# Four-block hybrid network, fp32: the turns between images of both attentions reordered, and the output-bias add moved from GpSimd to VectorE

## The diff under test

- `columns`, `columns_low` and their semaphores go by tile of 128 tokens instead of by image of 256. In the second attention this is 4 activations of 128 columns for each tile in place of 4 of 256 for the image.
- From the second image on, both transposes of a turn use bank 6, one after the other; bank 7 is left to the projection. The second transpose stands behind the first half of the projection, and the projection no longer waits for the columns' evictions. On ScalarE the first tile's columns stand ahead of the exponentials of unit 1 instead of behind.
- At the start of each attention, the second image's statistics and norms move from behind the first image's value evictions to between its query evictions and maxima.
- For later images both norms stand in unit 6, ahead of its maxima; before, one stood in unit 5 and one in unit 6, behind them.
- GpSimd's two additions of the output bias per image go; VectorE makes them in units 3 and 4 (`bias`).
- In the last image, the statistics for the next layer's norm are spread one tile each over units 2 to 7; before, six tiles stood in unit 2.

```diff
@@ -341,7 +341,6 @@
         UNITS = HEADS // 2
-        BOTH = slice(6, 8)
         def score_banks(n):
@@ -517,18 +516,10 @@
             def attention(l):
                 s = att
-                dst = R if l == 2 else HR
-                row = OB if l == 2 else VB
-                pool.wait_ge(ld_a2 if l == 2 else ld_rows3, 64 if l == 2 else 32)
                 for img in range(B):
                     b = img + B * AT[l]
                     for t in range(2):
                         roots(s, 2 * b + t + 1, t, twice=l == 3)
-                    for t in range(2):
-
-                        pool.wait_ge(s["xn"], HEAD + 2 * b + t + 1)
-                        at = dst[:, 2 * img + t, :]
-                        nc.gpsimd.tensor_tensor(at, at, row[:, :], ALU.add).then_inc(s["d"], 1)
                     if l == 2 and img == 1:
                         low_weights(12, 16)
@@ -704,6 +695,10 @@
                 b0 = B * AT[l]
                 low, per = split["l"], 4 if l == 2 else 1
                 columns_out, b_out = ("xf", b0) if l == 3 else ("xl", 0)
+
+                def bank_read(b, t):
+
+                    pe.wait_ge(s[columns_out], HEAD + 2 * (b - b_out) + t + 1)
                 if causal_:
                     pe.wait_ge(made, 4)
@@ -797,15 +792,12 @@
                         else:
                             pe.wait_ge(s["cl"], HEAD + NG * b)
                             pe.wait_ge(low, HEAD + 16 * AT[l] + 4 * per)
-                            if after:
-                                pe.wait_ge(s[columns_out], HEAD + b - b_out + 2)
-                            else:
-                                pe.wait_ge(s["ve"], HEAD + 2 * b + 2)
+                            pe.wait_ge(s["ve"], HEAD + 2 * b + 2)
                         project(b - 1, n, 7)
                     if n >= 2 and after:
                         c = 2 * (b + 1)
                         if n == 2:
-                            pe.wait_ge(s["xl"], HEAD + b + 2)
+                            pe.wait_ge(s["xl"], HEAD + c + 2)
                             if before:
                                 pe.wait_ge(s["res"], HEAD + 2 * b)
                             maps(b + 1, "q", 0, 7)
@@ -830,7 +822,7 @@
                 if l == 2:
                     pe.wait_ge(tok_a, NT // 2)
                     pe.wait_ge(tok_d, NT // 2)
-                pe.wait_ge(s["xl"], HEAD + b0 + 1)
+                pe.wait_ge(s["xl"], HEAD + 2 * b0 + 2)
                 pe.wait_ge(low, HEAD + 16 * AT[l] + per)
                 maps(b0, "q", 0, 4)
                 pe.wait_ge(low, HEAD + 16 * AT[l] + 2 * per)
@@ -843,27 +835,30 @@
                 values(b0, 0, 4)
                 values(b0, 1, 5)
                 for b in range(b0, b0 + B):
+                    after = b < b0 + B - 1
                     for n in range(UNITS):
-                        if n == 0 and b0 < b < b0 + B - 1:
+                        if n == 0 and after and b > b0:
+
                             pe.wait_ge(s["cn"], HEAD + NG * b)
                             rows_flip(b + 1, 0, 6)
-                            pe.wait_ge(s["ve"], HEAD + 2 * b + 2)
-                            rows_flip(b + 1, 1, 7)
                         flips(b, n)
                         if n + 2 < UNITS:
                             scores(b, n + 2)
-                        elif b < b0 + B - 1:
+                        elif after:
                             scores(b + 1, n + 2 - UNITS)
+                        if n % 2:
+                            if n == 1 and after:
+                                bank_read(b + 1, 1)
+                            sums_flip(b, n // 2)
+                        beside(b, n)
+                        if n == 0 and after and b > b0:
+                            bank_read(b + 1, 0)
+                            rows_flip(b + 1, 1, 6)
                         if n == 0 and b == b0:
                             pe.wait_ge(s["qe"], HEAD + 2 * b + 2)
                             rows_flip(b + 1, 0, 6)
                             pe.wait_ge(s["ke"], HEAD + 2 * b + 2)
                             rows_flip(b + 1, 1, 7)
-                        if n % 2:
-                            if n == 1 and b < b0 + B - 1:
-                                pe.wait_ge(s[columns_out], HEAD + b - b_out + 2)
-                            sums_flip(b, n // 2)
-                        beside(b, n)
                         if n % 2:
                             mixes(b, n // 2)
                 b = b0 + B - 1
@@ -1077,22 +1072,18 @@
                 xnh, cth = A["xn"][0], A["ctx"][0]
                 b0 = B * AT[l]
-                def columns(b, banks):
-                    act.wait_ge(s["tp"], HEAD + 2 * b + 2)
-                    src = PS[:, banks, :].rearrange("p t (k n) -> p k t n", k=KC)
-                    if l == 2:
-                        for t in range(2):
-                            ins = nc.scalar.activation(xnh[:, :, P * t:P * t + P], src[:, :, t, :], ACT.Copy)
-                        ins.then_inc(s["xh"], 1)
-                    else:
+                def columns(b, t, bank):
+                    act.wait_ge(s["tp"], HEAD + 2 * b + t + 1)
+                    q, src = slice(P * t, P * t + P), chunks(PS[:, bank, :])
+                    if l == 3:
                         if b > b0:
-                            act.wait_ge(s["xl"], HEAD + b)
+                            act.wait_ge(s["xl"], HEAD + 2 * b)
                         for k in range(KC):
-                            ins = nc.scalar.activation(A["xf"][:, k, :].rearrange("p (t n) -> p t n", t=2), src[:, k, :, :],
-                                                       ACT.Identity, scale=small("ln1s", k), bias=small("ln1b", k))
+                            ins = nc.scalar.activation(A["xf"][:, k, q], src[:, k, :], ACT.Identity, scale=small("ln1s", k), bias=small("ln1b", k))
                         ins.then_inc(s["xf"], 1)
-                        act.wait_ge(s["xf"], HEAD + b - b0 + 1)
-                        nc.scalar.activation(xnh.rearrange("p k n -> p (k n)"), A["xf"].rearrange("p k n -> p (k n)"), ACT.Copy).then_inc(s["xh"], 1)
+                        act.wait_ge(s["xf"], HEAD + 2 * (b - b0) + t + 1)
+                        src = A["xf"][:, :, q]
+                    nc.scalar.activation(xnh[:, :, q], src, ACT.Copy).then_inc(s["xh"], 1)
                 def keys_out(b, i, bank):
                     _, dst, _ = A["keep"][b % 2]
@@ -1124,7 +1115,8 @@
                         act.wait_ge(s["y"], HEAD + 2 * b)
                     nc.scalar.activation(cth[:, g, :], A["full"][g % 2], ACT.Copy).then_inc(s["ch"], 1)
-                columns(b0, slice(0, 2))
+                columns(b0, 0, 0)
+                columns(b0, 1, 1)
                 if l == 3:
                     act.wait_ge(ld_a3[1], 32)
@@ -1137,14 +1129,18 @@
                     after = b < b0 + B - 1
                     for n in range(UNITS):
+                        if n == 0 and b > b0:
+                            context_high(b - 1, NG - 1)
+                        if n == 0 and after:
+                            columns(b + 1, 0, 6)
+                        if n == 0 and b == b0:
+                            columns(b + 1, 1, 7)
                         if n + 1 < UNITS:
                             exps(b, n + 1)
                         elif after:
                             exps(b + 1, 0)
-                        if n == 0 and b > b0:
-                            context_high(b - 1, NG - 1)
-                        if n == 0 and after:
-                            columns(b + 1, BOTH)
+                        if n == 0 and after and b > b0:
+                            columns(b + 1, 1, 6)
                         if n == 1 and l == 2 and b == b0:
                             act.wait_ge(row_mm, 2 * KC * (HH - 1))
                             for k in range(KC):
@@ -1441,16 +1437,19 @@
                     r = rstd if l == 2 else rstd2
                     v.tensor_scalar(xn[:, t, :], row(img, t, R), mv[:, t, 0:1], r[:, t:t + 1], ALU.subtract, ALU.mult).then_inc(s["xn"], 1)
-                def columns_low(b, banks):
-                    dve.wait_ge(s["xh"], HEAD + b + 1)
-                    if l == 2:
-                        src = PS[:, banks, :].rearrange("p t (k n) -> p k t n", k=KC)
-                        for t in range(2):
-                            q = slice(P * t, P * t + P)
-                            ins = v.tensor_tensor(xnl[:, :, q], src[:, :, t, :], xnh[:, :, q].bitcast(F32), ALU.subtract)
-                    else:
-                        ins = v.tensor_tensor(xnl, A["xf"], xnh.bitcast(F32), ALU.subtract)
-                    ins.then_inc(s["xl"], 1)
+                def bias(b, t):
+
+                    if l == 3:
+                        dve.wait_ge(ld_rows3, 32)
+                    dve.wait_ge(s["xn"], HEAD + 2 * b + t + 1)
+                    at = row(b - b0, t, dst)
```

(46 more changed lines are left out.)

## The program it belongs to

```python
t = t + _L2_attn_ref(_ln_t(t), ...)
# _L2_attn_ref: 16 heads of 32
qkv = hidden_states @ Wqkv_w.T + Wqkv_b
scores = jnp.einsum('bthd,bshd->bhts', q, k) * softmax_scale
ctx = jnp.einsum('bhts,bshd->bthd', softmax(scores), v)
return ctx.reshape(b, s, d) @ out_w.T + out_b
...
# _L3_attn_ref, called with _ln_t(t)
h = x + _attention(_layernorm(x, ln1_scale, ln1_shift), Wq, Wk, Wv, Wo, bo)   # causal, + bo at its end
y = _gelu(_layernorm(h, ln2_scale, ln2_shift) @ W1 + b1)
return h + (y @ W2 + b2)
```

## The kernel as it stood

| | |
|---|---|
| median of 3 runs | 1973.03 us (1971.53 to 1974.64) |
| the profiled execution | 1973.72 us, span 1971.8 us, mean granted TensorE clock 0.934 |
| TensorE (PE) busy | 1754.3 us, 89% of the span |
| VectorE (DVE) busy | 1028.6 us, 52% |
| ScalarE (ACT) busy | 691.3 us, 35% |
| GpSimd (POOL) busy | 346.8 us, 18% |

### Its profile

One profiled execution on the slowest core, in us unless ns is written; L12 is line 12 of the kernel. 1 busy time (PEld: TensorE's weight loads), 2 busy tenths in 40 slices (PEclk: granted clock), 3 DMA queues, 4 the chain that ended last, 5 costly groups with the idle time before them and its releaser, 6 DMA issues.

```text
span 1971.8 us, 31759 instructions
## 1 busy us (share of the span) xinstructions
PE 1754.3 (89%) x9644; PEld 1449.3 (73%) x9645; DVE 1028.6 (52%) x1810; ACT 691.3 (35%) x1451; POOL 346.8 (18%) x426
## 2 busy tenths in 40 slices
PE   8998899879989999999379886799899898999982
PEld 4998676668768888888257764688788787898871
DVE  2323666754644435455357765434463635465665
ACT  1410333333333334334134332544343234344441
POOL 0300200000311212232111103100000242343430
PEclk9999899889999999999679995899999999999995
DMA  8000000010043334454400031000410015445566
GB/s 322 0 1 0 1 1 1 1 43 0 1 169 147 127 134 149 160 203 166 175 1 1 1 129 43 1 1 0 159 60 0 1 8 180 162 162 191 195 210 224
DMA packets 75317, 174.10 MB, mean 88 GB/s; under 512 B 16192, under 2 KB 22496, under 8 KB 69600
## 3 DMA queue, kind: packets, MB, share of 16 engines
q1 hardware_dynamic: 63968, 141.45, 20.3%
q0 software_dynamic: 11264, 31.53, 4.7%
HBM read 150.87 MB, written 22.08 MB: 88 GB/s over the span
## 4 chain that ended last, share of the span: by engine, by line
PE 69%; DVE 12%; DMA 3%; issue 2%; ACT 2%; POOL 1%; SPq 1%; DVEq 0%; ACTq 0%; POOLq 0%
PE PS L621 24%; PE PS L971 17%; PE PS L991 9%; PE PS L933 9%; PE PS L625 6%; PE PS L751 2%; PE PS L788 2%; DVE R L1407 2%; DMA WC<-in_e_gu 1%; DVE SC L1492 1%; DVE WE L1789 1%; DVE SC L1594 1%; DVE stat L1390 1%; DVE XL L1601 1%; DMA VB<-in_bo 0%
## 5 line engine op out<-in xcount | busy, mean ns | idle before, releaser
L971 PE MATMUL PS<-WE,XE 128*128 128x512 f32 (+1 forms) x1944 | 398.9, 363 | 8.6 <-DVE WE L1789 7.3
L971 PEld LDWEIGHTS PS<-WE,XE 128*128 128x128 f32 x1944 | 341.3, 191 | 50.5 <-issue 9.3
L621 PE MATMUL PS<-XH,GU 128*128 128x512 f32 x864 | 280.7, 394 | 13.9 <-DVE XL L1601 9.6
L625 PE MATMUL PS<-CST,SC 128*128 128x128 f32 (+2 forms) x1149 | 180.9, 297 | 86.4 <-DVE SC L1442 40.4
L625 PEld LDWEIGHTS PS<-CST,SC 128*128 128x128 f32 (+2 forms) x1149 | 146.1, 152 | 126.2 <-issue 54.5
L991 PE MATMUL PS<-WE,XE 128*128 128x512 f32 (+1 forms) x855 | 215.0, 403 | 12.8 <-DVE WE L1789 8.0
L1789 DVE TENSOR_TENSOR WE<-WC,WE 128x704 fp32r<-128x704 f32 (+2 forms) x144 | 191.6, 1370 | 66.3 <-ACT WE L1238 44.0
L933 PE MATMUL PS<-DN,HID 128*128 128x512 f32 x840 | 202.3, 390 | 3.4 <-DVE HID L1773 3.2
L621 PEld LDWEIGHTS PS<-XH,GU 128*128 128x128 f32 x864 | 164.3, 190 | 50.0 <-DVE XL L1601 9.9
L991 PEld LDWEIGHTS PS<-WE,XE 128*128 128x128 f32 (+1 forms) x855 | 158.5, 191 | 46.6 <-DVE WE L1789 8.8
L933 PEld LDWEIGHTS PS<-DN,HID 128*128 128x128 f32 x840 | 157.3, 188 | 37.5 <-DVE HID L1773 5.0
(11 more groups left out here) (257 smaller groups left out, 2523.7 us busy)
## 6 DMA issues: line engine op xcount, KB each, us to landing
WC<-in_e_gu SPq DMA_DIRECT2D x16, 2048.0 KB, 8.5
WC<-in_e_gu SPq DMA_DIRECT2D x32, 704.0 KB, 4.4
WC<-in_e_d SPq DMA_DIRECT2D x16, 1024.0 KB, 7.1
WC<-in_e_d SPq DMA_DIRECT2D x16, 512.0 KB
WAB<-ytok SPq DMA_DIRECT2D x8, 1024.0 KB, 12.6
WAB<-in_s_w SPq DMA_DIRECT2D x1, 5632.0 KB, 16.9
WAB<-in_base_gu SPq DMA_DIRECT2D x1, 4096.0 KB, 23.6
xrows<-SC SPq DMA_DIRECT2D x16, 256.0 KB, 3.0
```

Of the source, the lines that this page charges most:

```text
L621: last = nc.tensor.matmul(out, lhsT, rhs, start=n == 0, stop=n == len(pairs) - 1)
L625: return nc.tensor.transpose(out, src, ident if ident_ is None else ident_)
L971: last = nc.tensor.matmul(PS[:, 2 * blk + part, 0:bw], lhsT, rhs, start=k == 0 and m == 0, stop=k == KC - 1 and m == 2)
```

## Forecast, written ahead of the run

In the attentions TensorE was taken to be bound by short waits for VectorE, not its own work. Terms of 8 + 3.5 + 5 + 1.5 + 2 + 1 + 1 = 22 us, cut to 20, gave 1953 us, range 1945 to 1963.

## On the chip

Change in run time: -0.92%.

The changed kernel takes 1955.4 us (median of 4 runs, 1954.1 to 1957.6) beside 1973.8 us (1971.5 to 1975.8): a ratio of 0.9908, 95% interval 0.9891 to 0.9925, or 18 us less. The profiled execution has a span of 1953.5 us. Its page: instructions and busy time hardly move, VectorE's included, and GpSimd's falls by 19 us (346.8 before).

A forecast was written before the change was run, and what follows sets the result against it.

The forecast's parts named there:

- Ahead of the first image's start no work can go: Second attention: of 35.7 us of TensorE's waits for normed rows, 24.6 us was held fixed, leaving 11.1 us.
- 8 us back in the second attention from the early statistics: Second image's statistics and norms leave an 11.0 us pause and partly fit VectorE's idle time: 8 us gained.
- The first attention's term of 3.5 us: First attention: moving the second image's statistics and norms into VectorE's idle time gains 3.5 us.
- 5 us from the first attention's turns and 1.5 us from the second's: Projection no longer waits for the columns: 5 of 8.3 us gained in the first attention, 1.5 us in the second.
- 2 us from columns by tile at the two starts: At each attention's start, columns by tile let eviction overlap transposing: about 1 us each, 2 in all.
- 2 us back from the collisions of GpSimd with VectorE, 1 us spent on VectorE's additions: Removing 16 GpSimd bias adds that stretch VectorE copies gives about 2 us; adding on VectorE, units 3 and 4, costs 1.
- 1 us from the spread statistics: Spreading the six statistics, which stood in unit 2 of the last image, gains 1 us.
- Held back by the next wait: Norms ahead of unit 6's maxima and columns ahead of unit 1's exponentials keep back some gain: 22 us becomes 20.

The follow-up runs named there:

- the turns alone: Only the turns' reordering, with columns by tile of 128, put on the kernel before: 1970.1 us beside 1974.9 us, ratio 0.9969.

## Looking back

### Why the prediction was right in its number and wrong in part of its sum

The forecast was 1953 us (1945 to 1963), 20 us faster; measured 1955.4 us, 18 us faster. Direction and size hold. The sum behind them had one term missing, one of the wrong sign, two sized wrongly and two that came to nothing. These cancelled, so that the nearness of the number is in good part luck.

**Main cause.** The gain has three parts. (1) The start of the second attention no longer waits for the output-bias row: 6.6 us, shown by a kernel that only moved that wait behind the inverse roots (1967.3 us beside 1974.9 us, from first expert addition to first normed row 6.4 us in place of 13.0 us), and by the changed kernel with its bias part undone (ratio 0.9942 where the whole change has 0.9908). (2) The reordered turns take 9.2 us out of the first attention's two later turns, where two waits of 2.8 us and the half-clock stretches behind them went, and lose in the first turn and in the second attention; alone, they gave a ratio of 0.9969, 6.1 us. (3) The second image's statistics, moved ahead of the first image's maxima and value evictions, gave 3.5 us in the first attention and 3.0 us in the second by the trace; alone the ratio was 0.9948. The place of the later norms and the spread statistics, put alone on the kernel before, gave a ratio of 1.0003 (0.9984 to 1.0021): nothing that shows.

**"Ahead of the first image's start no work can go": wrong.** The prediction set aside 24.6 us of TensorE's wait at the start of the second attention as fixed. GpSimd's program had a wait for the bias row ahead of the inverse roots, though only the additions behind them use the row. The row was the last of ten loads given to one queue; it landed 9.8 us after its issue, and the roots began at 974.25 us, where the variance had stood since 966.55 us. The bias's move took the wait along. The diff showed the wait and the chain showed the load by name; the prediction read the move as one of 1.26 us additions only.
**8 us back in the second attention from the early statistics: 3.0 us.** The mechanism was right and larger than read at its place: the pause of 11.0 us shrank to 0.2 us in the changed kernel, and with this part alone the start was 9.0 us shorter. But image 0 then took 5.6 us more, half of it in unit 2 and half in unit 0. Before, TensorE's stretch at half clock (17.1 us at a granted 0.50) lay over the second half of the pause and over units 0 and 1; with the pause gone, a stretch of 10.2 us reached into unit 2, which is full of dense products, and its 24 matmuls took 5.02 us in place of 3.05 us. In unit 0, the pause had covered work of TensorE that now stands in the chain: ScalarE's columns of the second image followed 1.1 us of transposes before, and follow 4.8 us of transposes and scores now. The prediction read the 11.0 us as empty time, and had kept back 2 us in all. The first attention's term of 3.5 us was met (3.5 us).

**5 us from the first attention's turns and 1.5 us from the second's: 9.2 and a loss.** In the first attention the two waits of 2.8 us for the low columns went as forecast, and with them the stretches at half clock that had followed them, which the prediction hadn't counted: the 12 matmuls behind the wait took 2.99 us in place of 4.45 us at the one turn and 2.98 us in place of 5.46 us at the other. In the second attention, columns of one tile take ScalarE 1.50 + 0.63 us, and VectorE's eviction of the second tile stands ahead of the sums of unit 1. TensorE stands idle for 1.75 us for that in the chain of waits of the changed kernel:

```profile
1053.02 0.85 PE PS L746 x8
1053.87 1.75 issue
1055.62 0.41 PE PS L616 x2
```

VectorE's timeline at this place: the eviction waits 1.94 us for ScalarE, and the sums come behind it.

```profile
1054.38 0.69 DVE L1452 TENSOR_TENSOR XNL<-WAB,XNH 128x512 fp32r<-128x512 f32 x1 [1.94 <-ACT XNH L1086]
1054.99 0.20 DVE L1497 RECIPROCAL rinv<-sums 128x8 f32<-128x8 f32 x1
1055.22 0.29 DVE L1500 COPY WAB<-rinv 128x256 f32<-128x256 f32 x1
```

With the turns alone the image before the last turn took 45.3 us in place of 43.5 us there. That this order is the cause is read from the trace and was not tried by itself. In the first turn of both attentions the columns stand ahead of the exponentials of unit 1, and image 0 took 2.1 and 4.2 us more with the turns alone. That is only in part the order: TensorE waited 2.5 us once for exponentials in the first attention, but 2.7 of the 4.2 us in the second are a unit of dense products at half clock (24 matmuls in 4.96 us in place of 3.05 us).

**2 us from columns by tile at the two starts: met where it was expected.** With the turns alone, TensorE's first product of normed columns started 7.95 us behind the first evicted row in the first attention, in place of 8.90 us, and 8.91 us behind the first normed row in the second, in place of 10.30 us. How much of it reached the end of the run isn't shown.

**2 us back from the collisions of GpSimd with VectorE, 1 us spent on VectorE's additions: about even.** The collision is real, and in the two attentions it stretched nine of VectorE's instructions before the change, by 0.8 to 1.1 us each. Where a GpSimd addition of 1.26 us started just ahead, VectorE's norm of a tile took 1.46 us:

```profile
979.78 1.26 POOL L531 TENSOR_TENSOR H<-H,VB 128x512 f32<-128x512 f32 x1
```

```profile
979.86 1.46 DVE L1440 TENSOR_SCALAR H<-R,mv,rstd 128x512 f32<-128x512 f32 x1 [1.85 <-POOL rstd L508]
```

After the change the same instruction takes 0.55 us:

```profile
962.61 0.55 DVE L1436 TENSOR_SCALAR H<-R,mv,rstd 128x512 f32<-128x512 f32 x1 [1.85 <-POOL rstd L507]
```

The Trainium skill (SBUF — State Buffer, Who interferes with whom) says that when VectorE runs in a 2-port mode, which a `tensor_scalar` can enter, whichever of the two engines issues first holds the shared port pair for its whole instruction. An estimate by that rule, 1.26 less 0.08 us of head start and then 0.55 us, is 1.7 us; the trace has 1.46 us, which is near. Yet with the bias part undone in the changed kernel the first attention took the same 224.8 us: there GpSimd's 8 additions stretched only two of VectorE's instructions, by 1.05 us each, and 8 additions on VectorE come to the same. TensorE's waits for VectorE's copies of the inverse sums, which the prediction meant to shorten by this, stayed in the second attention: 8.2 us before, 8.4 us after. The bias part alone on the kernel before gave more, 12.2 us by the ratio; some 3 us of that was a stretch at half clock that moved off unit 2 of the first image, and in the changed kernel it lies off that unit with the bias part and without it (5.9 us for the unit in both).

**1 us from the spread statistics: nothing that shows.** The blocked unit got 3.3 us shorter in both attentions, and the last two projections of the first attention then ran at half clock and took 8.64 us in place of 5.85 us. The spread was tried together with the norms' new place, not by itself.

**"Held back by the next wait": right in kind.** The early statistics, the turns and the spread with the norms gave 3.5, 8.9 and 1.2 us in the first attention's traces, 13.6 us, and 11.2 us together. In the changed kernel a wait of TensorE for exponentials, which the prediction named, is new: 2.6 us in the first attention and 5.5 us in the second. How the shortfall divides between such waits and the half-clock stretches isn't shown.

### What to carry to other kernels

Look for the waits that stand at the head of an engine's function for data that only a later instruction needs: if the chain of waits names a load whose data nothing there reads, moving one line may be worth as much as a reordering. When a pause of TensorE goes, look at which units the stretches at half clock will then cover and at what the pause had covered, since the time off the pause is not the time off the run: here 9.0 us off one start left 3.0 us, and 2.8 us off one wait gave 4.2 us. Parts that each gain alone need not add up; to size one, take it out of the finished kernel as well.

### What the runs showed of the hardware

- TensorE ran at half clock with much of its time busy. In the changed kernel's last image of the first attention it is busy 14.2 of 17.1 us and has a granted clock of 0.50 all through:

```profile
370.10:387.20 17.10, 14.21 (x74) 8.56 (x74) 12.25 (x27) 6.64 (x26) 0.00 (x0) 0.50 0.00 1
```

- At two turns of the first attention before the change, TensorE waited 2.8 us for the low columns and stood at half clock for 3.4 and for 6.8 us, from 267.3 and 318.5 us, about where the waits ended. In all, nine of ten such waits in the traces with the old turns had such a stretch; in the three traces without the wait none stood at these turns.
- Stretches at half clock moved with small changes of the schedule: one of 10.2 us began at 213.1 to 213.8 us in three of the kernels, where unit 2 of the first image took 5.6 to 5.9 us, and at 219.5 to 220.7 us in three others, where it took 8.1 to 8.2 us.
- Four of ScalarE's activations of 128 columns take 1.50 us, four of 256 columns 1.93 us: half the columns save a fifth of the time, so that cutting an eviction by tile costs ScalarE 1.1 us more per image in the second attention (2 x 1.50 beside 1.93 us).
